# Last gathered tile and first two message tiles of a graph layer run alone, with direct first gathers

### What is the reference?

```python
# x: (100000, 64) f32, src, dst: (25000,) int32, sorted by dst, edge_attr: (25000, 64)
h = relu(layernorm(x))
z = concat([h[dst], h[src], edge_attr], axis=1)            # 25000 x 192
signal = softplus(batchnorm(z @ W_core.T + b_core))        # batchnorm over all 25000 edges
gate = sigmoid(batchnorm(z @ W_filter.T + b_filter))
out = x + h + segment_sum(gate * signal, dst, 100000)
```

### What was edited?

- The indices of dst and src are loaded from two queues (SyncE and ScalarE) instead of one, and the gathers of the first four turns read their index straight from the loaded table instead of a copy made by ScalarE.
- The last turn of the first pass is cut into its first three tiles and its last tile, each with its own chain of small instructions, its own semaphores and its own PSUM banks. Its edge half is multiplied first. On TensorE, the chain of the three tiles is interleaved with the product of the turn before it. In every turn of the first pass the edge product now comes ahead of the node product.
- The statistics of all turns but the last two are joined ahead of them; three records (turn before last, first three tiles, last tile) are joined at the end.
- The first turn of the second pass is cut into two tiles and two tiles: the first two go through affine step, transpose, exponentials, logarithm, message and run alone, and GpSimd scatters them on a semaphore of their own.
- The loads of the first four turns' kept rows are issued ahead of the last two turns' stores of the first pass.
- `signal` and `msg` lie in PSUM banks instead of SBUF; one of two steps between variance and scale is taken ahead of the reciprocal root.

```diff
-    EARLY = E - G * P
+    FIRST = (G - 1) * P
+    HEAD = 2
+    EARLY = E - 2 * G * P
-        signal = sb("signal", [P, G, D])
-        msg = sb("msg", [P, G, D])
-        kept_ps = pre_ps, var_ps
+        kept_ps = row_ps, var_ps
+        end_turned_ps, end_centred_ps, end_var_ps = turned_ps[1], centred_ps[1], row_ps
+        first_pre_ps, end_pre_ps = edge_ps, pre_ps
+        head_ps = centred_ps[0]
+        signal, msg = (bank[:, 0:G * D].rearrange("p (t d) -> p t d", t=G) for bank in (first_pre_ps, end_pre_ps))
...
@@ sync
-            for k, table in enumerate((dst, src)):
...
+            load_index(sp, 0, dst, idx_loaded)
...
-            run_turns(sp, turn, LOOPED, TURNS + RING)
+            run_turns(sp, turn, LOOPED, TURNS + RING - 2)
+            wait_turn(sp, y_ready, Turn(sp, 0, NODE_TURNS - 1), PIECES)
+            for k in range(RING):
+                wait_slot(sp, keep_stored, Turn(sp, 0, k), 1)
+                load_kept(Turn(sp, 0, k))
+            for k in range(TURNS + RING - 2, TURNS + RING):
+                turn(Turn(sp, 0, k))
...
@@ gpsimd, gathers
-                wait_turn(pool, turned, t.back(RING))
-                wait_turn(pool, idx_staged, t)
-                pool.sem_inc(waited, 1)
+                early = isinstance(t.i, int) and t.within(RING)
+                if early:
+                    pool.wait_ge(idx_loaded, IDX_LOADED)
+                else:
+                    wait_turn(pool, turned, t.back(RING))
+                    wait_turn(pool, idx_staged, t.back(RING))
+                    pool.sem_inc(waited, 1)
                 for tile in range(G):
+                    landed = end_gathered if t.is_number(TURNS - 1) and tile == G - 1 else gathered[t.j]
                     for side in range(2):
+                        if t.is_number(0) and tile == 0 and side == 1:
+                            pool.wait_ge(src_loaded, IDX_LOADED)
+                        at = t.j * G + tile
+                        index = idx[:, side, at:at + 1] if early else gather_idx[:, t.j, side, tile:tile + 1]
...
@@ gpsimd, scatter
-                wait_turn(pool, value_ready, t)
+                if t.is_number(0):
+                    pool.wait_ge(head_value, 1)
+                else:
+                    wait_turn(pool, value_ready, t)
                 for tile in range(G):
+                    if t.is_number(0) and tile == HEAD:
+                        wait_turn(pool, value_ready, t)
...
@@ scalar
+            load_index(act, 1, src, src_loaded)
             nc.scalar.preload_act_table_set("natural_log_exp_and_others")
             act.wait_ge(idx_loaded, IDX_LOADED)
+            act.wait_ge(src_loaded, IDX_LOADED)
-            for j in range(RING):
-                stage_idx(Turn(act, 0, j))
...
@@ tensor, end of the first pass
-            turn_rows(late)
-            centre(late)
-            variance(late)
-            product(late)
-            turn_rows(last)
-            centre(last)
-            variance(last)
-            product(last)
+            turn_edges(late)
+            turn_ends(late)
+            turn_edges(last)
+            centre(late)
+            # edge product of the last turn's first three tiles
+            variance(late)
+            product_edges(late)
+            # transpose of the first three tiles; then centre them
+            product_nodes(late)
+            pe.wait_ge(end_gathered, 2 * 16)
+            # transpose of the last tile; variance of three; centre, edge product, variance of the last
+            wait_turn(pe, h_ready, last)
+            nc.tensor.matmul(first_pre_ps[:, first], wt_nodes[:], ends_h[:, b, first], start=False, stop=True).then_inc(
+                multiplied, 1)
+            pe.wait_ge(end_h, 1)
+            nc.tensor.matmul(end_pre_ps[:, 0:P], wt_nodes[:], ends_h[:, b, end], start=False, stop=True).then_inc(
+                end_multiplied, 1)
...
@@ vector, second pass
-            for k in range(2):
-                V.tensor_scalar(an[:, k, :], pre[:, k * G * P:(k + 1) * G * P], bn_scale, bn_shift, ALU.mult,
-                                ALU.add).then_inc(affine_done, 1)
+            for at, done in ((slice(0, HEAD * P), head_affine), (slice(HEAD * P, G * P), affine_done),
+                             (slice(G * P, 2 * G * P), affine_done)):
+                V.tensor_scalar(an[:].rearrange("p b e -> p (b e)")[:, at], pre[:, at], bn_scale, bn_shift, ALU.mult,
+                                ALU.add).then_inc(done, 1)
+            head = slice(0, HEAD)
+            dve.wait_ge(head_log, 1)
+            # signal, msg, two steps of run and the value of two tiles, on semaphores of their own
```

More of the change, by code:

```diff
@@ L184, in gnn_layer @@
         keep_t = sb("keep_t", [D, 2, G * P])
-        stats = sb("stats", [P, TURNS, 6])
-        last_stats = sb("last_stats", [P, 2, 6])
+        stats = sb("stats", [P, TURNS - 1, 6])
+        last_stats = sb("last_stats", [P, 4, 6])
         early = sb("early", [P, 2])
@@ L283, in gnn_layer @@
         y_kept = sem("y_kept")
+        end_gathered = sem("end_gathered")
+        end_turned = sem("end_turned")
+        end_copied = sem("end_copied")
+        end_centred = sem("end_centred")
+        end_squared = sem("end_squared")
+        end_var = sem("end_var")
+        end_ln = sem("end_ln")
+        end_rstd = sem("end_rstd")
+        end_h = sem("end_h")
+        end_multiplied = sem("end_multiplied")
+        end_pre = sem("end_pre")
+        head_affine = sem("head_affine")
+        head_turned = sem("head_turned")
+        head_abs = sem("head_abs")
+        head_exp = sem("head_exp")
+        head_log = sem("head_log")
+        head_gate = sem("head_gate")
+        head_signal = sem("head_signal")
+        head_msg = sem("head_msg")
+        head_value = sem("head_value")
         keep_stored = sems("keep_stored")
@@ L595, in _ @@
             copy_turned(late)
+            wait_turn(act, multiplied, last.back(RING))
+            wait_turn(act, edge_turned, last)
+            nc.scalar.copy(edge_t[:, last.j].rearrange("c k p -> c (k p)"), edge_ps[:, 0:G * P // 2]).then_inc(
+                edge_copied, 1)
             square_ends(late)
             root_ends(late)
-            keep_pre(late)
[L599 to L602, removed]
+            first, end = slice(0, FIRST), slice(FIRST, G * P)
@@ new lines, in _ @@
+            b = last.j % 2
+            wait_turn(act, centred, last.back(2))
+            wait_turn(act, turned, last)
+            nc.scalar.copy(ends_t[:, b, first], turned_ps[b][:, first]).then_inc(ends_copied, 1)
+            wait_turn(act, var_done, late)
+            wait_turn(act, centred, last)
+            nc.scalar.activation(ends_sq[:, first], centred_ps[b][:, first], ACT.Square).then_inc(squared, 1)
+            keep_pre(late)
+            act.wait_ge(end_turned, 1)
+            nc.scalar.copy(ends_t[:, b, end], end_turned_ps[:, 0:P]).then_inc(end_copied, 1)
@@ new lines, in _ @@
+            wait_turn(act, h_ready, last.back(2))
+            wait_turn(act, var_done, last)
+            nc.scalar.activation(ends_ln[:, first], var_ps[:, first], ACT.Ln, bias=eps[:], scale=1.0).then_inc(ln_ready, 1)
+            act.wait_ge(end_centred, 1)
+            nc.scalar.activation(ends_sq[:, end], end_centred_ps[:, 0:P], ACT.Square).then_inc(end_squared, 1)
+            wait_turn(act, ln_ready, last)
+            nc.scalar.activation(ends_rstd[:, b, first], ends_ln[:, first], ACT.Exp, scale=-0.5).then_inc(rstd_ready, 1)
@@ new lines, in _ @@
+            act.wait_ge(end_var, 1)
+            nc.scalar.activation(ends_ln[:, end], end_var_ps[:, 0:P], ACT.Ln, bias=eps[:], scale=1.0).then_inc(end_ln, 1)
+            act.wait_ge(end_ln, 1)
+            nc.scalar.activation(ends_rstd[:, b, end], ends_ln[:, end], ACT.Exp, scale=-0.5).then_inc(end_rstd, 1)
+            wait_turn(act, multiplied, last)
+            last_pre = last.at(G * P)
+            nc.scalar.activation(pre[:, last_pre:last_pre + FIRST], first_pre_ps[:, first], ACT.Identity, bias=bias[:],
+                                 scale=1.0).then_inc(pre_copied, 1)
@@ L604, in _ @@
+            act.wait_ge(end_multiplied, 1)
+            nc.scalar.activation(pre[:, last_pre + FIRST:last_pre + G * P], end_pre_ps[:, 0:P], ACT.Identity,
+                                 bias=bias[:], scale=1.0).then_inc(end_pre, 1)
             act.wait_ge(bn_var, 1)
@@ L680, in turn_rows, with turn_ends @@
                 last.then_inc(edge_turned, 1)
+            def turn_ends(t):
+                if not t.within(TURNS):
+                    return
+                b = t.j % 2
                 wait_turn(pe, ends_copied, t.back(2))
@@ L702, in variance, with add_edges, product_edges, product_nodes @@
                 nc.tensor.matmul(var_ps[:], mean_of[:], ends_sq[:], start=True, stop=True).then_inc(var_done, 1)
-            def product(t):
+            def add_edges(bank, t, pairs):
+                parts = bank[:].rearrange("c (k s p) -> c s k p", s=2, p=P)
```

(117 more changed lines are left out.)

97 lines of the change are left out of this document (68 added, 29 removed).

### What did one profiled run look like?

The page is one execution under the profiler, slowest core; times in us unless marked ns, Lnnn a source line. Parts: engine busy times, 40 slices in busy tenths (PEclk is TensorE's granted clock), DMA queues, the critical chain, the costliest instruction groups (busy, mean ns, idle before and its releaser), DMA issues. The chain is left out here.

```text
span 791.4 us, 8854 instructions
## 1 busy us (share of the span) xinstructions
PE 380.2 (48%) x1183; PEld 221.4 (28%) x1183; DVE 558.9 (71%) x1187; ACT 387.2 (49%) x879; POOL 573.5 (72%) x608
## 2 busy tenths in 40 slices
PE   0565575555655556665555666563333333333300
PEld 0233333333333333333323333242222222222200
DVE  0898889999899989989999995374544455444530
ACT  1454444555444545454445454296556655555510
POOL 6777777777777777777777777057777777777773
PEclk9778868888788888878898889655555555555555
DMA  5355555555555555555555533111111111111000
GB/s 137 80 180 161 161 163 165 166 166 166 165 164 165 166 166 166 165 165 166 166 165 165 163 109 102 40 57 49 48 48 49 48 42 48 48 42 48 29 22 10
DMA packets 49547, 89.66 MB, mean 113 GB/s; under 512 B 15169, under 2 KB 24111, under 8 KB 49536
## 3 DMA queue, kind: packets, MB, share of 16 engines
q1 hardware_dynamic: 30576, 71.01, 27.9%
q0 software_dynamic: 18960, 18.54, 10.0%
HBM read 51.82 MB, written 38.45 MB: 114 GB/s over the span
## 5 line engine op out<-in xcount | busy, mean ns | idle before, releaser
L437 POOL DMA_INDIRECT ends<-in_x,gather_idx x392 | 371.1, 947 | 121.3 <-issue 119.2
L469 POOL DMA_INDIRECT out<-edge,scatter_idx x195 | 197.4, 1012 | 83.7 <-issue 51.5
L685 PE MATMUL turned_ps<-ident,ends 128*128 128x128 f32 x196 | 43.4, 362 | 184.1 <-DMA ends<-in_x,gather_idx 184.0
L574 ACT ACTIVATE node_ln<-node_var,eps 128x17 f32<-128x17 f32 x46 | 14.3, 310 | 160.9 <-DVE node_var L845 160.9
L879 DVE SCALAR_TENSOR_TENSOR row_ps<-node_y,row_ps 128x448 f32<-128x448 f32 x138 | 74.6, 540 | 12.2
L685 PEld LDWEIGHTS turned_ps<-ident,ends 128*128 128x128 f32 x196 | 28.6, 181 | 194.3 <-issue 152.8
L702 PE MATMUL var_ps<-ends_sq,mean_of 128*128 128x512 f32 x98 | 79.9, 912 | 3.9 <-ACT ends_sq L566 3.9
L989 DVE COPY scatter_idx<-run_idx 128x4 int32 (+1 forms) x49 | 8.3, 170 | 102.8 <-DMA out<-edge,scatter_idx 102.8
L710 PE MATMUL pre_ps<-ends_h,wt_nodes 128*128 128x512 f32 x98 | 76.8, 878 | 5.6 <-DVE ends_h L897 4.8
L747 PE MATMUL turned_ps<-ident,ends_t 128*128 128x128 f32 x196 | 54.5, 433 | 49.4 <-ACT ends_t L620 41.6
L888 DVE TENSOR_TENSOR node_y<-row_ps,nodes 128x448 f32<-128x448 f32 x138 | 73.4, 532 | 3.2
(11 more groups left out here) (119 smaller groups left out, 704.7 us busy)
## 6 DMA issues: line engine op xcount, KB each, us to landing
nodes<-in_x SPq DMA_DIRECT2D x45, 544.0 KB, 5.2
out<-node_y SPq DMA_DIRECT2D x45, 544.0 KB, 3.1
ends<-in_x,gather_idx POOLq DMA_INDIRECT x392
y_keep<-keep_t SPq DMA_DIRECT2D x49, 128.0 KB, 2.4
nodes<-y_keep SPq DMA_DIRECT2D x49, 128.0 KB, 2.6
edge<-in_edge_attr SPq DMA_DIRECT2D x49, 112.0 KB
out<-edge,scatter_idx POOLq DMA_INDIRECT x195, 2.2
edge<-in_edge_attr SPq DMA_DIRECT2D x49, 15.0 KB
```

The lines of the kernel that those rows point to most:

```text
L437: pool.indirect_dma_start(out=ends[:, t.j, tile, side, :], out_offset=None, in_=x, in_offset=bass.IndirectOffsetOnAxis(ap=gather_idx[:, t. ...
L469: pool.indirect_dma_start(out=out, out_offset=bass.IndirectOffsetOnAxis(ap=scatter_idx[:, t.j, tile:tile + 1], axis=0), in_=value[:, t.j, ...
L685: last = nc.tensor.transpose(turned_ps[b][:, tile * P:(tile + 1) * P], ends[:, t.j, tile].rearrange("p s d -> p (s d)"), ident[:])
```

### How fast was the old version?

| what | value |
|---|---|
| time, median of 3 | 792.14 us |
| the profiled execution's own time | 793.5 us |
| its span | 791.4 us |
| GpSimd busy | 573.5 us (72%), 608 instructions |
| VectorE busy | 558.9 us (71%) |
| ScalarE busy | 387.2 us (49%) |
| TensorE matmul busy | 380.2 us (48%) |
| busy on GpSimd from 500 to 520 us | 0.00 us |
| GpSimd instructions and busy time from 600 to 700 us | 77, 76.84 us |
| ScalarE, one logarithm of 128x512 at 516.90 us | 0.72 us |
| ScalarE, one exponential of 128x256 at 517.65 us | 0.42 us |
| VectorE, two affine steps of 128x512 from 514.03 us | 1.00 us |

### What happened to the run time?

Faster: a run takes 2.4% less time than it did.

The changed kernel takes 773.84 us (median of 5 runs, 773.52 to 775.05), against 792.20 us for the kernel before beside it (5 runs, 792.1 to 793.56): a ratio of 0.9761, 95% interval 0.9744 to 0.9777. The forecast was 781.5 us with a range of 778.8 to 785.0 us; the gain is 18.4 us where 10.6 were forecast.

The account below looks back on a forecast made before the run. GpSimd's gathers and scatters were taken to set the length of both passes, with an idle gap between. Savings of 1.1 + 7.0 + 0.25 + 2.25 = 10.6 us gave 781.5 us, 8 in 10 between 778.8 and 785.0 us.

Parts of the forecast that it names:

- the start: Before the first gather: src on a second queue and no copy leave GpSimd's constants as the limit; 1.1 us less.
- the shortened step between variance and scale: Between the passes, at the joined statistics: a shorter step gives 0.25 us less.
- the two tiles that go ahead: From joined statistics to first scatter: halved runs (0.6) and narrower steps (about 1.65) give 2.25 us less.
- The other two tiles: First turn of the second pass: they must be ready two scatters later (2.6 us), and should be.
- lie off the path, since VectorE runs ahead of GpSimd: Second pass: kept rows loaded earlier and signal and msg in PSUM were given no term in the sum.
- the cut of the last turn: End of the first pass: three earlier tiles and one narrow tile bring the joining near 505; 7.0 us less.
- The named way to the other side: Second pass: changed traffic slows each of 195 scatters by 0.06 us, costing 11.7 us, so 793.2 us; slower given 0.03.

### Why was the prediction wrong, and where it was right?

**Main cause of the outcome.** The kernel took 773.84 us instead of 792.20. GpSimd stood idle for less time between the passes, 10.75 of the 18.60 us between the two profiled spans: edge products first, with a granted TensorE clock that stayed up through them in this profile, the last gathered tile alone, two message tiles ahead. Then 5.75 us come from scatters that VectorE's reads no longer hold back, 1.14 us from the start, and 0.95 us over the 392 gathers, which are not the change's: a kernel with the first pass of before had 1.04 us less there too. The profiles gave 8.0 us more than the 10.6 us forecast; 5.75 of them are the scatters, 1.27 the stretch up to the joined statistics, 0.95 the gathers.

**What held.** GpSimd's indirect DMAs set the length of both passes: its gathers run back to back, and the time won before the first gather and between the last gather and the first scatter comes off the end, with 14.39 and 14.38 us behind the last scatter. For the shortened step between variance and scale and the two tiles that go ahead, 0.25 and 2.25 us were forecast; from the joined statistics to the first scatter 2.48 us fell away, and with the first turn whole 2.19 us of them came back and the kernel took 776.26 us. The other two tiles were ready in time, as forecast: the third scatter begins 0.30 us behind the end of the second, as plain issue.

**What failed: that signal and msg in PSUM "lie off the path, since VectorE runs ahead of GpSimd", a term put at nothing.** It is true that VectorE runs ahead: 44 times, 102.8 us in all, it waits for earlier scatters to land. But it delays GpSimd without being waited for. Beside the multiplication of 0.42 us that read signal and gate from SBUF, 25 of the 195 scatters took 1.17 to 1.23 us instead of 0.98. With both tiles in PSUM and nothing else changed, no scatter was long and the scatters spanned 249.82 us instead of 255.56; the kernel took 786.71 us against 793.45 us (ratio 0.9918, 0.9893 to 0.9944), of which about 1 us is not the scatters'. With both put back to SBUF in the changed kernel the scatters spanned 5.04 us more and it took 779.35 us, 5.5 us more. So 5 to 5.7 us of the 18.4 come from there, the largest part of what the forecast lacked. With signal alone in PSUM no scatter beside the multiplication was long, though msg was still written to SBUF, so it is the second operand read from SBUF that counts. The Trainium skill's page "SBUF — State Buffer", section "Who interferes with whom", says that a VectorE instruction with two SBUF inputs contends with a GpSimd instruction that reads SBUF. The trace agrees: 25 long scatters with two inputs in SBUF, none in 42 meetings with one in PSUM. The same section says "Issue order, not op shape, decides who blocks." The trace agrees where the scatter started 0.05 us or more after the multiplication. In the two cases where it started only 0.01 and 0.03 us after, it was the multiplication that became longer, 0.47 and 0.50 us; the trace gives starts, not issues, and does not settle which was issued first there. The profile before showed the effect: a mean of 1012 ns where the median was 985.

**What failed in its reason: the start.** The forecast took 1.1 us off because, without ScalarE's copy, GpSimd's own constants would become the limit. The first gather came 1.14 us earlier, but the constants were done at 3.29 us and the trace names the load of the dst indices as the releaser. In three other kernels with the same start the gather began at 3.80 to 3.85 us, with the constants done at the same time. The size came out by luck.

**What was mis-sized: the cut of the last turn, put at 7.0 us.** The joined statistics came 8.27 us nearer to the last gather, and the nearness of 7.0 is luck, because the forecast gave all of it to the cut. With the last turn whole the changed kernel took 777.59 us, so the cut gives 3.8 us (2.7 to 3.1 us in the traces). The other large part is the order of the products, which the forecast did not count: the edge product needs nothing of the layer norm's chain and now runs while TensorE waits for it. With that order alone the kernel before took 787.59 us against 793.16 (ratio 0.9928, 0.9907 to 0.9949), and 12.43 us passed from the last gather to the joined statistics instead of 17.34 us. By the products' own durations about 2.0 of these 4.9 us are the order itself (an estimate) and the rest is TensorE's granted clock. In the profile before the clock fell from 1.00 (2.4 GHz) to 0.50 (1.2 GHz) at about 495 us, while TensorE stood idle from 494.2 to 496.6 us, and came back at about 502 us; the node and edge products of the last but one turn took 3.75 us there, and 1.96 us in a profile that had 1.00.

**The named way to the other side**, that changed traffic makes each scatter slower by 0.06 us, was right in its place and wrong in its sign: traffic beside the scatters does change their length, by 0.03 us each in the mean, and the change took it away.

**What stays open** is why the clock falls in one execution and not in another. From 492 to 496 us matmuls were busy for 1.32 us before and 1.52 us with signal alone in PSUM, and the clock fell behind it; with both tiles in PSUM they were busy for 1.49 us and it stayed at 1.00 until 504 us. No run held the clock fixed, so it is not shown either that the new order keeps it up; with the new order and the last turn whole it was at 0.50 from 491 to 493 us, and the edge product, 1.91 us long instead of 1.03, still ended before the node product could start.

### What carries over to other kernels?

When one engine's many equal instructions set the time, compare the mean of their durations with the least: if they differ, look for what the neighbours do at the start of the long ones, even neighbours that nobody waits for. On VectorE, an operand moved from SBUF to PSUM can be worth more to GpSimd than to VectorE. At a seam between passes, put the matmuls that need nothing of the last chain ahead of the wait for it, in program order, before cutting tiles smaller.

### What did the runs show of the hardware?

- An indirect DMA on GpSimd that starts 0.05 to 0.11 us into a 0.42 us VectorE multiplication with two SBUF operands takes 0.19 to 0.25 us longer (25 cases before, 24 with the tiles put back). With one of the two operands in PSUM it takes 0.98 us (42 cases after the change; 43 of 0.98 to 0.99 us with signal alone in PSUM).
- Where the scatter starts 0.01 or 0.03 us after the multiplication, the multiplication is the one that loses: it took 0.47 and 0.50 us, and the scatter its 0.98 us. From 0.05 us on the scatter loses.
- The same first pass took 15.93, 17.34 and 20.14 us from its last gather to the joined statistics in three profiles, with TensorE's granted clock at 1.00 until about 504 us, at 0.50 from about 495 to 502 us, and at 0.50 from 496 to 512 us. The kernel before spread over 5.8 us in its runs, the kernel with the edge product first over 1.0 us.
